# Decoder layer on eight cores: the self-attention's output projection in three passes of split operands

## The chip, the cores and the metric

The kernel runs on all eight cores of one Trainium2 chip, one launch, and the metric is the time in microseconds (us) of the slowest core. There is no exchange between the cores. Each core works on one of two batches and writes 64 of its 256 rows; the self-attention, which every later row needs, is computed for all 256 rows on each core.

## The reference, cut to what matters

One decoder layer, all in float32, with a layer normalisation behind each of three blocks: a causal self-attention with ALiBi slopes (32 heads of 16), a cross-attention to 512 context rows and the 256 rows themselves (32 query heads, 8 key and value heads of 128, RMS norms on queries and keys), and a grouped feed-forward with a permutation of the columns. The change is in the last line of the self-attention, `out @ w_proj`:

```python
qkv = hidden_states @ w_attn + b_attn            # (2, 256, 512) @ (512, 1536)
...
attn = jax.nn.softmax(scores, axis=-1)           # scores: causal, 32 heads of 16
out = jnp.einsum('bhqk,bkhd->bqhd', attn, v).reshape(B, S, HIDDEN)
return out @ w_proj + b_proj                     # w_proj: (512, 512)
...
x = _layernorm(x + _L0_attn_ref(x, ...), axis=-1)
x = _layernorm(x + _L0_xattn_ref(x, ctx_4096, ...), axis=-1)
x = _layernorm(x + _L0_ffn_ref(x, ...), axis=-1)
```

## The kernel before, in words

The program is written engine by engine, with semaphores by hand. One list, `ORDER` (made by `order_of_work`), says in which order every engine takes the steps of the self-attention and the cross-attention; each engine runs through it and does its own share of a step, so a step's place in the list fixes its place in the queue of TensorE (PE), ScalarE (ACT), VectorE (DVE) and GpSimd (POOL) alike. Engines run in order; an instruction that waits holds what is behind it on its engine.

Most products run in three passes (`three_passes`, lines 218 to 220 of the profile): each operand is split into a high half of type float32r (made by a copy on ACT) and a low half (the difference, made on DVE or POOL), and the three products hi·hi, hi·lo and lo·hi are accumulated, each as one float32r matmul. Some products run on plain float32 operands instead; each such matmul is two TensorE records in the profile. The output projection of the self-attention is one of these: step `Y` (line 1130), eight matmuls, sixteen records.

The steps that matter here:

- `E j`: for head j of 32, DVE adds the position bias to the scores and takes the row extreme (line 825), ACT takes the exponential (line 639). `S j`: PE makes the scores of heads j and j+1 (lines 1043, 1046), two heads ahead, once DVE has emptied their banks. `T j`: PE transposes the probabilities (line 1098), DVE copies them out (line 848).
- `R a`, `PV a`: for pair a of head groups (8 heads, a from 0 to 3), DVE and POOL make the reciprocal of the row sums; PE makes the attended values (lines 1106, 1113); ACT copies the reciprocals out of PSUM into `aT[:, a, :]` (line 644); DVE multiplies them by the values (line 851).
- `part (u, i)`, `KV u`: one quarter of unit u of the cross-attention's keys or values, 3 matmuls of 128x512, put between the heads as filling. `KR`, `KT`, `KL`, `VL`: RMS norm (DVE line 861 `k_ms`, POOL lines 553, 555), transposes (line 1120) and the splits of such a unit. `T`, `PV` and `KT` share a ring of two PSUM banks, so each waits until the one before last is emptied.
- `WS (l, i)`: a quarter of staged weights l is split: high half on ACT (line 604), low half on POOL (line 509). The first four loads are split on DVE.
- `Y (j, ends)`: the projection for row tile j, first the three chunks that come from pairs 0 to 2, then (`ends` = 1) the chunk of pair 3.
- `LS`, `LV`, `LX`: residual sum on DVE (line 877), statistics on DVE with the inverse root on POOL (line 522), normalisation on DVE (line 813). `XT j` transposes the normalised rows on PE (line 1136), ACT and DVE split them (lines 680, 884); the units from u = 8 on need them.

Around the change the list reads: `part` of unit 5, `T 30`, `Y (0,0)`, `T 31`, `R 3`, `part (6,2)`, `part (6,3)`, `PV 3`, `part (7,0)`, `part (7,1)`, `Y (0,1)`, `LS 0`, `LV 0`, `LX 0`, `Y (1,0)`, `Y (1,1)`, `LS 1`, `LV 1`, `XT 0`, `part (7,2)`, `part (7,3)`, `LX 1`, `part (8,0)`. DVE makes the low half of `XT 0` behind `LS 1` and `LV 1`, and PE's `part (8,0)` waits for it.

Weights come through four slots of `staged`. A slot is loaded again when `consumed` allows it; the slot of `w_proj` is free when both row tiles of `Y` are done.

Of the kernel before, what the change touches and what calls it, by code (L numbers as in the profile page):

```python
# [65 lines left out]
         + [("O", h) for h in range(4, KVH)])  # L66
SECOND_KEYS, SECOND_VALUES = LOADS.index(("K", 1)), LOADS.index(("V", 1))
SLOTS = 4
SPLITS = [l for l, (what, _) in enumerate(LOADS) if what in ("wv", "wq", "wk", "ctx", "K", "V")]
ON_VECTOR = 4  # L70
RING = (4, 7)

# [1 line left out]
def order_of_work():  # L74
# [20 lines left out]
    for j in range(SA_HEADS):  # L95
        unit_done, before, halves_before, halves = None, made, halves, []
        made = []
        if 2 <= j < 4 * QUAD or j >= 4 * QUAD and j % 2 == 0:
            u, k = parts.pop(0)
            order.append(("part", (u, k)))  # L100
            unit_done = u if k == KT - 1 else None
        if QUAD - AHEAD <= j < SA_HEADS - AHEAD and j % 2 == 0:
            order.append(("S", j + AHEAD))
        order.append(("E", j))
        if j == 1:
            order += [("CS", i) for i in range(KT)] + [("VB", 0)] + [("WS", (LOADS.index(("K", 0)), i)) for i in range(2)]
        elif j in (2, 3):
            order.append(("WS", (LOADS.index(("K", 0)), j)))
        elif j == 4:
            order.append(("XB", 0))  # L110
        if j >= LAG:
            order.append(("T", j - LAG))
        order += [("KR", u) for u in before] + halves_before
        if unit_done is not None:
            order.append(("KV", unit_done))
            if UNITS[unit_done][1] == "K":
                made = [unit_done]
            else:
                halves.append(("VL", unit_done))
        if j in transposed:  # L120
            order.append(("KT", transposed[j]))
            halves.append(("KL", transposed[j]))
        if j >= 2 * QUAD and j % (2 * QUAD) == 1:
            order.append(("R", j // (2 * QUAD) - 1))
        if j >= 2 * QUAD and j % (2 * QUAD) == LAG:
            order.append(("PV", j // (2 * QUAD) - 1))
        if j in (9, 11, 13, 15):
            order.append(("WS", (LOADS.index(("V", 0)), (9, 11, 13, 15).index(j))))
    order += [("part", a) for a in parts] + [("KV", 5), ("part", (6, 0)), ("part", (6, 1)), ("T", SA_HEADS - 2), ("Y", (0, 0)), ("T", SA_HEADS - 1), ("R", PAIRS - 1),
              ("part", (6, 2)), ("part", (6, 3)), ("KV", 6), ("PV", PAIRS - 1), ("part", (7, 0)), ("part", (7, 1)), ("Y", (0, 1)), ("LS", 0), ("LV", 0),  # L130
              ("LX", 0), ("Y", (1, 0)), ("Y", (1, 1)), ("LS", 1), ("LV", 1), ("XT", 0), ("part", (7, 2)), ("part", (7, 3)), ("LX", 1)]

    units((8, 9), (), (), (("KV", 7),), (("XT", 1),), (("SELR", 0),), (), (("SELT", 0),))
# [110 lines left out]
def build(nc, d):  # L244
    with ExitStack() as ctx:
# [30 lines left out]
        with ExitStack() as scope:  # L276
# [6 lines left out]
            with ExitStack() as second:  # L283
                f = Tensors(nc, second)

                q_first = f.sb("q_first", [P, KT, P])
                q_hi, q_lo = f.sb("q_hi", [P, KT, P], F32R), f.sb("q_lo", [P, KT, P], F32R)
                k_first = [f.sb("k_first_even", [P, KT, P]), k_first_odd]
                padded = [f.sb(f"v_{n}", [P, TT, D]) for n in ("even", "odd")]
                kT = [(f.sb(f"kT_{n}_hi", [P, KT, S], F32R), f.sb(f"kT_{n}_lo", [P, KT, S], F32R)) for n in ("even", "odd")]  # L290
                s_sb = f.sb("s_self", [P, QUAD, 3 * P])
                pT_third = f.sb("pT_third", [P, QUAD, 3 * P])
                aT = f.sb("attended", [P, KT, S])

                rinv = f.sb("rinv_self", [P, TT, QUAD, 2, SA_DIM])
            with ExitStack() as third:
# [44 lines left out]
        p_made, rsum_inverted, rinv_made = t.sem("p_made"), t.sem("rsum_inverted"), t.sem("rinv_made")  # L341
        ring_full = {what: t.sem(f"ring_full_{what}") for what in RING_STEPS}
        t_out, att_rinv, att_out = t.sem("transposed_out"), t.sem("attended_rinv"), t.sem("attended_out")
        kv_ps, kg_out, ksq_made = t.sem("kv_ps"), t.sem("kg_out"), t.sem("ksq_made")
        kss_made, kms_made, kinv_made, knrm_made = (t.sem(n) for n in ("kss_made", "kms_made", "kinv_made", "knrm_made"))
        vg_hi, vg_lo, kx_hi, kx_lo = t.sem("vg_hi"), t.sem("vg_lo"), t.sem("kx_hi"), t.sem("kx_lo")
# [25 lines left out]
        def consumed(eng, l):  # L372

            what, h = LOADS[l]
            if l in SPLITS:
                n = SPLITS.index(l)
                if n < ON_VECTOR:
                    eng.wait_ge(lo_vector, KT * (n + 1))
                else:
                    eng.wait_ge(lo_pool, KT * (n + 1 - ON_VECTOR))  # L380
            elif what == "proj":
                eng.wait_ge(y_ps, TT)
            elif what == "Q":
                eng.wait_ge(ring_full["QP"], h + 1)
            else:
                eng.wait_ge(w_ps, h + 1)
# [4 lines left out]

        def split_to(l, i):
            what, _ = LOADS[l]
            if what == "wv":
                return values_weights(i)
            pair = {"wq": (v_hi[:, 0:KT, :], v_lo[:, 0:KT, :]), "wk": (k_hi[:, :, 0:D], k_lo[:, :, 0:D]),
                    "ctx": (cT_hi, cT_lo)}.get(what) or kv_w[what]
# [90 lines left out]
        def _(pool):  # L488
# [17 lines left out]
            def split_lo(l, i):  # L506
                pool.wait_ge(w_his, KT * SPLITS.index(l) + i + 1)
                hi, lo = split_to(l, i)
                nc.gpsimd.tensor_tensor(lo, staged[:, l % SLOTS, i, :], f32(hi), ALU.subtract).then_inc(lo_pool, 1)  # L509

            for v in padded:
                nc.gpsimd.memset(v[:], 0.0).then_inc(zeros, 1)
# [11 lines left out]
            for what, a in ORDER:  # L524
# [23 lines left out]
                elif what == "KR":  # L548
                    n = K_UNITS.index(a)
                    pool.wait_ge(kms_made, n + 1)  # L550
                    if n >= 1:
# [2 lines left out]
                    pool.wait_ge(kinv_made, n + 1)  # L554
                    nc.gpsimd.tensor_tensor(k_rows[:, n % 2], k_rows[:, n % 2], k_inv[:].rearrange("p (h a) -> p h a", a=1)
                                            .to_broadcast([P, GH, HD]), ALU.mult).then_inc(knrm_made, 1)
                elif what == "LV":
                    pool.wait_ge(var_made, a + 1)
                    inverse_root(rstd[:, a:a + 1], var[:, a:a + 1]).then_inc(rstd_made, 1)
# [36 lines left out]
        def _(act):  # L596
            def split_hi(l, i):
# [2 lines left out]
                    act.wait_ge(kv_ps, FIRST_GROUP - 1)  # L600
                elif LOADS[l] == ("V", 1):
                    act.wait_ge(kv_ps, FIRST_GROUP)
                hi = split_to(l, i)[0]
                nc.scalar.activation(hi, as_written(staged[:, l % SLOTS, i, :], hi), ACT.Copy).then_inc(w_his, 1)  # L604

# [22 lines left out]
            for what, a in ORDER:  # L628
# [12 lines left out]
                                             accum_out=rsum[:, c % 4, i, qt:qt + 1]).then_inc(p_made, 1)  # L641
                elif what == "PV":
                    act.wait_ge(ring_full[what], ring_count(what, a))
                    nc.scalar.activation(aT[:, a, :], bank[:, ring_bank(what, a), S:2 * S], ACT.Copy).then_inc(att_rinv, 1)
                elif what == "KV" and UNITS[a][1] == "K":
                    n = K_UNITS.index(a)
                    act.wait_ge(kv_ps, a + 1)
# [86 lines left out]
        def _(dve):  # L734
# [80 lines left out]
            for what, a in ORDER:  # L815
# [32 lines left out]
                    nc.vector.tensor_copy(pT_of[c % 3][:, i, :], bank[:, ring_bank(what, a), 0:3 * P]).then_inc(t_out, 1)  # L848
                elif what == "PV":
                    dve.wait_ge(att_rinv, a + 1)  # L850
                    nc.vector.tensor_tensor(aT[:, a, :], bank[:, ring_bank(what, a), 0:S], aT[:, a, :], ALU.mult).then_inc(att_out, 1)
                elif what == "KR":
                    n = K_UNITS.index(a)
                    dve.wait_ge(ksq_made, n + 1)
# [112 lines left out]
        def _(pe):  # L967
# [118 lines left out]
            for what, a in ORDER:  # L1086
# [35 lines left out]
                elif what == "Y":  # L1122

                    j, ends = a
                    l, w = slot_of("proj", 0)
                    staged_in(pe, l)
                    pe.wait_ge(att_out, PAIRS - 1 + ends)
                    pe.wait_ge(s_out, SA_HEADS)
                    for i in (KT - 1,) if ends else range(KT - 1):
                        last = nc.tensor.matmul(bank[:, j, :], aT[:, i, tokens(j)], w[:, i, :], start=i == 0, stop=i == KT - 1)  # L1130
                    if ends:
                        last.then_inc(y_ps, 1)
                elif what == "XT":
# [173 lines left out]
```

## Time and profile before

| what | us |
|---|---|
| median of 3 runs | 273.45 |
| lowest and highest | 273.02 and 273.79 |
| the profiled execution, its own time | 275.34 |
| its span on the slowest core (core 2) | 272.8 |
| spans of the other seven cores | 269.4 to 270.6 |
| TensorE busy in the span | 252.9 |

The span runs from the first to the last instruction of a core. All rows below are of core 2. In rows of the timeline a number of matmuls of one kind is merged (x6 is six records), and a bracket gives how long the engine was idle before the row and what released it. A matmul's duration holds its drain, so back-to-back matmuls overlap; their rate is read from the starts.

### The profile page before, as it was taken

The page shows a single profiled execution, that of the slowest core. Times are in us where ns is not written, and L with a number is a line of the kernel's source. Part 1 is how long each engine was busy: PE and PEld are TensorE (multiplying, and loading weights), DVE is VectorE, ACT ScalarE, POOL GpSimd, SP SyncE. Part 2 cuts the span into 40 slices and gives each one's busy share as a digit, 9 for nine tenths or more (in the row PEclk, how much of TensorE's full clock was granted, in tenths as well). Part 3 has the DMA queues.
Part 4 walks back from the last instruction along what each step waited for, and adds up shares of the span by engine and source line. Part 5 has one row for each costly group of instructions (what it writes and reads, how often), then busy time and mean ns, then how long its engine had stood idle before and what let it go on. Part 6 is the DMA issues. An engine that isn't in the chain of part 4 may idle for free.

```text
span 272.8 us, 4744 instructions; the slowest of 8 cores (269.4 to 272.8 us)
## 1 busy us (share of the span) xinstructions
PE 252.9 (93%) x1657; PEld 190.9 (70%) x1657; DVE 144.3 (53%) x409; ACT 129.7 (48%) x324; POOL 84.7 (31%) x114
## 2 busy tenths in 40 slices
PE   7999598989798998998999999999999889999991
PEld 7998376766565656476786775888886687756880
DVE  2887647786868345435854632343354817451313
ACT  3785637788767103135775342233442625342220
POOL 5014445544300000315554110333422534560100
PEclk9999869999999999999999999999999979999998
DMA  6989955002200006064374897300002595200000
GB/s 170 295 225 300 203 209 154 2 0 72 85 4 0 1 1 156 0 154 150 81 232 127 187 314 185 115 0 4 0 0 39 106 317 178 94 2 1 2 0 19
DMA packets 17634, 28.55 MB, mean 105 GB/s; under 512 B 3582, under 2 KB 4108, under 8 KB 17612
## 3 DMA queue, kind: packets, MB, share of 16 engines
q1 hardware_dynamic: 17612, 28.26, 37.4%
q8 instruction: 13, 0.21, 0.3%
q14 instruction: 9, 0.07, 0.1%
HBM read 28.12 MB, written 0.13 MB: 104 GB/s over the span
## 4 chain that ended last, share of the span: by engine, by line
PE 57%; issue 7%; DVE 5%; DMA 3%; POOL 1%; ACT 1%; POOLq 0%; SPq 0%; DVEq 0%
PE bank L218 9%; PE bank L220 8%; PE bank L219 8%; PE bank L1160 5%; PE bank L1225 5%; PE bank L1190 5%; PE bank L1198 3%; PE bank L1166 3%; DMA perm_cols_i<-in_perm 3%; PE bank L1130 3%; PE bank L1098 1%; PE bank L1120 1%; PE bank L1106 1%; DVE s_self L825 1%; PE bank L1172 1%
## 5 line engine op out<-in xcount | busy, mean ns | idle before, releaser
L639 ACT ACTIVATE s_self<-s_self,nm_self 128x128 f32<-128x128 f32 x64 | 28.5, 446 | 18.4 <-DVE nm_self L825 17.7
L553 POOL TENSOR_TENSOR k_inv<-k_ms,minus_half 128x4 f32<-128x4 f32 x12 | 12.1, 1011 | 51.9 <-DVE k_ms L861 51.6
L708 ACT ACTIVATE pT_hi<-bank 128x512 fp32r<-128x512 f32 x24 | 13.5, 597 | 28.2 <-PE bank L1198 28.0
L825 DVE CUSTOM_DVE_ANT_0 s_self<-bank,distance 128x128 f32<-128x128 f32 x64 | 19.9, 348 | 0.0
L848 DVE COPY pT_self<-bank 128x384 f32<-128x384 f32 x24 | 13.3, 555 | 11.9 <-PE bank L1098 11.9
L939 DVE TENSOR_TENSOR pT_lo<-bank,pT_hi 128x512 fp32r<-128x512 f32 x24 | 15.7, 683 | 7.0 <-ACT pT_hi L708 7.0
L916 DVE TENSOR_REDUCE x_max<-bank 128x1 f32<-128x768 f32 x16 | 15.2, 953 | 6.2 <-PE bank L1190 6.2
L1098 PE MATMUL bank<-ident,s_self 128*128 128x128 f32 x96 | 16.9, 292 | 1.1 <-ACT s_self L639 0.9
L218 PE MATMUL bank<-wk_hi,cT_hi 128*128 128x512 f32 x32 | 14.9, 467 | 3.1 <-POOL wk_lo L509 3.0
L699 ACT ACTIVATE prob<-bank,x_nm,q_rms 128x768 f32<-128x768 f32 x16 | 15.9, 991 | 3.9 <-DVE x_nm L919 3.8
L667 ACT ACTIVATE v_hi<-bank 128x512 fp32r<-128x512 f32 x12 | 7.1, 594 | 20.9 <-PE bank L220 20.9
L870 DVE SCALAR_TENSOR_TENSOR k_lo<-bank,norm_weights,k_hi 128x512 fp32r<-128x512 f32 x12 | 9.0, 747 | 14.6 <-ACT k_hi L676 14.6
L676 ACT ACTIVATE k_hi<-bank,norm_weights 128x512 fp32r<-128x512 f32 x12 | 8.2, 683 | 16.6 <-PE bank L1120 16.6
L218 PE MATMUL bank<-pT_hi,v_hi 128*128 128x256 f32 x48 | 16.0, 334 | 0.0
L1225 PE MATMUL bank<-staged,oT 128*64 128x512 f32 x64 | 15.4, 603 | 0.6 <-DVE oT L934 0.6
L1160 PE MATMUL bank<-staged,own_T 128*64 128x512 f32 x64 | 15.5, 605 | 0.0
L1098 PEld LDWEIGHTS bank<-ident,s_self 128*128 128x128 f32 x96 | 11.3, 146 | 5.8 <-DVE pT_self L848 1.5
L509 POOL TENSOR_TENSOR wk_lo<-staged,wk_hi 128x512 fp32r<-128x512 f32 x8 | 10.4, 1327 | 13.7 <-ACT wk_hi L604 13.7
L1198 PEld LDWEIGHTS bank<-ident,prob 128*128 128x128 f32 x96 | 10.8, 141 | 5.2 <-issue 3.2
L865 DVE TENSOR_TENSOR v_lo<-bank,v_hi 128x512 fp32r<-128x512 f32 x12 | 8.3, 688 | 10.3 <-ACT v_hi L667 10.3
L219 PE MATMUL bank<-pT_lo,v_hi 128*128 128x256 f32 x48 | 13.7, 285 | 0.0
L220 PE MATMUL bank<-pT_hi,v_lo 128*128 128x256 f32 x48 | 13.7, 285 | 0.0
(235 smaller groups left out, 686.1 us busy)
## 6 DMA issues: line engine op xcount, KB each, us to landing
staged<-in_Wq SPq DMA_DIRECT2D x8, 1024.0 KB, 8.0
staged<-in_Wo SPq DMA_DIRECT2D x8, 1024.0 KB, 9.2
staged<-in_w_attn SPq DMA_DIRECT2D x12, 256.0 KB, 6.6
staged<-in_Wk SPq DMA_DIRECT2D x2, 1024.0 KB, 11.1
staged<-in_Wv SPq DMA_DIRECT2D x2, 1024.0 KB, 12.6
staged<-in_ctxT SPq DMA_DIRECT2D x4, 256.0 KB, 12.2
staged<-in_w_proj SPq DMA_DIRECT2D x1, 1024.0 KB, 16.5
x_rows<-in_x SPq DMA_DIRECT2D x2, 256.0 KB, 3.3
```

The costliest lines, as they stand in the source:

```text
L218: nc.tensor.matmul(out, a_hi, b_hi, start=first, stop=False)
L219: nc.tensor.matmul(out, a_hi, b_lo, start=False, stop=False)
L220: return nc.tensor.matmul(out, a_lo, b_hi, start=False, stop=last)
L639: nc.scalar.activation(s_sb[:, i, b:e], s_sb[:, i, b:e], ACT.Exp, bias=nm[:, c % 2, i, qt:qt + 1], scale=-1.0, accum_out=rsum[:, c % 4, i, ...
L699: nc.scalar.activation(prob[:, n % 4].rearrange("p (a e) -> p a e", a=2), bank[:, 2 * tt:2 * tt + 2, 0:HALF], ACT.Exp, bias=xnm[:, n % 4:n ...
L825: nc.vector.tensor_tensor_reduce(out=s_sb[:, i, b:e], in0=bank[:, i, b:e], in1=rel[:, rel0:S], scale=SLOPES[h], scalar=3e38, op0=ALU.add, ...
L916: nc.vector.reduce_max(mx[:, n % 4:n % 4 + 1], bank[:, 2 * tt:2 * tt + 2, 0:HALF], AX.XY).then_inc(mx_made, 1)
L939: nc.vector.tensor_tensor(pT_lo[:, 2 * p:2 * p + 2, :], bank[:, ring_bank(what, a), :].rearrange("p (a r) -> p a r", a=2), f32(pT_hi[:, 2 ...
L1098: last = nc.tensor.transpose(bank[:, ring_bank(what, a), tokens(j)], s_sb[:, a % QUAD, tokens(j)], ident[:])
L1160: last = nc.tensor.matmul(bank[half * OWN:(half + 1) * OWN, ring_bank(what, a), :], own_T[:, k, :], w[:, k, :], start=i == 0, stop=i == KT ...
L1198: last = nc.tensor.transpose(bank[:, ring_bank(what, a), tokens(kt * XT + tt)], prob[:, (XT * h + tt) % 4, tokens(2 * p + kt)], ident[:])
L1225: last = nc.tensor.matmul(bank[half * OWN:(half + 1) * OWN, 6, :], oT[:, a % 2, g, :], w[:, g, :], start=a == 0 and g < 2, stop=a == KVH - ...
```

## The change

The projection is computed in three passes of high and low halves, as most other products are.

- `w_proj` becomes one of the split loads: four `WS` steps at heads 17, 19, 21 and 23, each a copy of 128x512 on ACT and a subtraction of 128x512 on POOL, into the place that `wv` used at the start (`values_weights`, parts of `v_hi`, `v_lo`, `k_hi`, `k_lo`). The slot of `staged` is free when POOL has done the fourth.
- The attended values of pair a, now in one buffer `aT` of 128x256, get a step `AS a`: a high half on ACT and a low half on POOL, 128x256 each. `AS 0` to `AS 2` are put at heads 12, 20 and 28, two heads after the `PV` step; `AS 3` directly behind `PV 3`.
- `PV a` on ACT waits for the low half of the pair before, as the buffer is one.
- `Y` waits for `att_lo` (POOL) where it waited for `att_out` (DVE), and issues 24 float32r matmuls in place of 8 of float32.
- The scratch space for dynamic DMAs is set to 1024 from 4096.

```diff
-SPLITS = [l for l, (what, _) in enumerate(LOADS) if what in ("wv", "wq", "wk", "ctx", "K", "V")]
+SPLITS = [l for l, (what, _) in enumerate(LOADS) if what in ("wv", "wq", "wk", "ctx", "K", "V", "proj")]
...
+        if j >= 2 * QUAD and j % (2 * QUAD) == LAG + 2:
+            order.append(("AS", j // (2 * QUAD) - 1))
...
+        if j in (17, 19, 21, 23):
+            order.append(("WS", (LOADS.index(("proj", 0)), (17, 19, 21, 23).index(j))))
...
-              ("part", (6, 2)), ("part", (6, 3)), ("KV", 6), ("PV", PAIRS - 1), ("part", (7, 0)), ("part", (7, 1)), ("Y", (0, 1)), ("LS", 0), ("LV", 0),
+              ("part", (6, 2)), ("part", (6, 3)), ("KV", 6), ("PV", PAIRS - 1), ("AS", PAIRS - 1), ("part", (7, 0)), ("part", (7, 1)), ("Y", (0, 1)), ("LS", 0), ("LV", 0),
...
-                aT = f.sb("attended", [P, KT, S])
+                aT = f.sb("attended", [P, S])
+                aT_hi, aT_lo = f.sb("attended_hi", [P, KT, S], F32R), f.sb("attended_lo", [P, KT, S], F32R)
...
-            elif what == "proj":
-                eng.wait_ge(y_ps, TT)
...
+                elif what == "AS":
+                    pool.wait_ge(att_hi, a + 1)
+                    nc.gpsimd.tensor_tensor(aT_lo[:, a, :], aT[:], f32(aT_hi[:, a, :]), ALU.subtract).then_inc(att_lo, 1)
...
+                elif LOADS[l] == ("proj", 0):
+                    act.wait_ge(v_ps, TT)
...
-                    nc.scalar.activation(aT[:, a, :], bank[:, ring_bank(what, a), S:2 * S], ACT.Copy).then_inc(att_rinv, 1)
+                    if a >= 1:
+                        act.wait_ge(att_lo, a)
+                    nc.scalar.activation(aT[:], bank[:, ring_bank(what, a), S:2 * S], ACT.Copy).then_inc(att_rinv, 1)
+                elif what == "AS":
+                    act.wait_ge(att_out, a + 1)
+                    nc.scalar.activation(aT_hi[:, a, :], aT[:], ACT.Copy).then_inc(att_hi, 1)
...
-                    nc.vector.tensor_tensor(aT[:, a, :], bank[:, ring_bank(what, a), 0:S], aT[:, a, :], ALU.mult).then_inc(att_out, 1)
+                    nc.vector.tensor_tensor(aT[:], bank[:, ring_bank(what, a), 0:S], aT[:], ALU.mult).then_inc(att_out, 1)
...
-                    staged_in(pe, l)
-                    pe.wait_ge(att_out, PAIRS - 1 + ends)
+                    pe.wait_ge(lo_pool, KT * (SPLITS.index(l) + 1 - ON_VECTOR))
+                    pe.wait_ge(att_lo, PAIRS - 1 + ends)
                     pe.wait_ge(s_out, SA_HEADS)
                     for i in (KT - 1,) if ends else range(KT - 1):
-                        last = nc.tensor.matmul(bank[:, j, :], aT[:, i, tokens(j)], w[:, i, :], start=i == 0, stop=i == KT - 1)
+                        last = three_passes(nc, bank[:, j, :], aT_hi[:, i, tokens(j)], aT_lo[:, i, tokens(j)], *split_to(l, i),
+                                            i == 0, i == KT - 1)
...
-    nc = bacc.Bacc("TRN2", target_bir_lowering=False, num_devices=1, dynamic_dma_scratch_size=4096)
+    nc = bacc.Bacc("TRN2", target_bir_lowering=False, num_devices=1, dynamic_dma_scratch_size=1024)
```

## Rows read from the trace of the kernel before

**Rows 1.** The page's busy times, share of the span and instructions of each engine.

```profile
PE 252.9 (93%) x1657; PEld 190.9 (70%) x1657; DVE 144.3 (53%) x409; ACT 129.7 (48%) x324; POOL 84.7 (31%) x114
```

**Rows 2.** Two windows: length; PE, PEld, DVE, ACT, POOL busy; PEclk, DMA share, GB/s.

```profile
65.00:79.00 14.00, 12.42 (x124) 8.93 (x122) 11.35 (x51) 10.04 (x38) 2.89 (x6) 1.00 0.26 77
...
97.30:104.30 7.00, 6.31 (x21) 3.18 (x20) 4.58 (x10) 1.20 (x2) 1.10 (x2) 1.00 0.11 20
```

**Rows 3.** TensorE in order of time, from the first `Y` to unit 8.

```profile
89.85 2.74 PE L1130 MATMUL bank<-staged,attended 128*128 128x512 f32 x6
92.42 0.49 PE L1098 MATMUL bank<-ident,s_self 128*128 128x128 f32 x3
...
97.35 4.45 PE L1130 MATMUL bank<-staged,attended 128*128 128x512 f32 x10
101.64 0.60 PE L1136 MATMUL bank<-ident,x_rows 128*128 128x128 f32 x4
...
104.36 0.47 PE L218 MATMUL bank<-wk_hi,xT_hi 128*128 128x512 f32 x1 [0.75 <-issue]
104.67 0.39 PE L219 MATMUL bank<-wk_lo,xT_hi 128*128 128x512 f32 x1
...
107.00 0.40 PE L220 MATMUL bank<-wk_hi,xT_lo 128*128 128x512 f32 x1
```

**Rows 4.** VectorE in order of time, from the last attended values to `xT_lo`.

```profile
96.57 0.43 DVE L851 TENSOR_TENSOR attended<-bank,attended 128x256 f32<-128x256 f32 x1 [0.90 <-ACT attended L644]
98.40 0.69 DVE L877 TENSOR_TENSOR x_rows<-bank,x_rows 128x512 f32<-128x512 f32 x1 [1.41 <-PE bank L1130]
...
100.89 0.55 DVE L813 TENSOR_SCALAR x_rows<-x_rows,mv,rstd 128x512 f32<-128x512 f32 x1 [0.67 <-POOL rstd L522]
101.84 0.69 DVE L877 TENSOR_TENSOR x_rows<-bank,x_rows 128x512 f32<-128x512 f32 x1 [0.40 <-PE bank L1130]
...
103.58 0.68 DVE L884 TENSOR_TENSOR xT_lo<-bank,xT_hi 128x512 fp32r<-128x512 f32 x1
```

**Rows 5.** TensorE in order of time: three waits between the heads.

```profile
61.27 0.49 PE L1043 MATMUL bank<-k_first_even,q_first 32*128 32x128 f32 x4 [0.93 <-DVE nm_self L825]
...
63.02 0.63 PE L1120 MATMUL bank<-ident,k_rows 128*128 128x128 f32 x4 [0.42 <-POOL k_rows L555]
...
86.38 0.52 PE L1098 MATMUL bank<-ident,s_self 128*128 128x128 f32 x3 [0.50 <-ACT s_self L639]
```

**Rows 6.** ScalarE in order of time: a split, exponentials of heads 10, 18, 20, 29, reciprocals.

```profile
50.10 0.61 ACT L604 ACTIVATE wv_hi<-staged 128x512 fp32r<-128x512 f32 x1
50.62 0.39 ACT L639 ACTIVATE s_self<-s_self,nm_self 128x128 f32<-128x128 f32 x1
...
65.97 0.40 ACT L639 ACTIVATE s_self<-s_self,nm_self 128x128 f32<-128x128 f32 x1 [0.73 <-DVE nm_self L825]
...
71.32 0.40 ACT L639 ACTIVATE s_self<-s_self,nm_self 128x128 f32<-128x128 f32 x1 [0.88 <-DVE nm_self L825]
...
85.03 0.18 ACT L639 ACTIVATION_READ_ACCUMULATOR s_self<-s_self,nm_self 128x1 f32 x1
85.25 0.40 ACT L639 ACTIVATE s_self<-s_self,nm_self 128x128 f32<-128x128 f32 x1
...
96.15 0.38 ACT L644 ACTIVATE attended<-bank 128x256 f32<-128x256 f32 x1 [1.21 <-PE bank L1113]
```

**Rows 7.** GpSimd in order of time: the third quarter of the value weights.

```profile
59.34 1.30 POOL L509 TENSOR_TENSOR wv_lo<-staged,wv_hi 128x512 fp32r<-128x512 f32 x1 [2.70 <-ACT wv_hi L604]
```

**Rows 8.** VectorE in order of time, between the heads.

```profile
59.84 0.83 DVE L861 TENSOR_SCALAR k_ms<-k_ss 128x4 f32<-128x4 f32 x1
...
70.47 0.17 DVE L861 TENSOR_SCALAR k_ms<-k_ss 128x4 f32<-128x4 f32 x1
...
75.34 0.74 DVE L870 SCALAR_TENSOR_TENSOR k_lo<-bank,norm_weights,k_hi 128x512 fp32r<-128x512 f32 x1
...
78.31 0.24 DVE L838 RECIPROCAL rsum_inv<-rsum_self 128x16 f32<-128x16 f32 x1
```

More of the change, by code:

```diff
@@ L343, in build @@
         t_out, att_rinv, att_out = t.sem("transposed_out"), t.sem("attended_rinv"), t.sem("attended_out")
+        att_hi, att_lo = t.sem("attended_hi"), t.sem("attended_lo")
         kv_ps, kg_out, ksq_made = t.sem("kv_ps"), t.sem("kg_out"), t.sem("ksq_made")
@@ L393, in split_to @@
             what, _ = LOADS[l]
-            if what == "wv":
+            if what in ("wv", "proj"):
                 return values_weights(i)
@@ L508, in split_lo @@
                 hi, lo = split_to(l, i)
-                nc.gpsimd.tensor_tensor(lo, staged[:, l % SLOTS, i, :], f32(hi), ALU.subtract).then_inc(lo_pool, 1)
+                nc.gpsimd.tensor_tensor(lo, as_written(staged[:, l % SLOTS, i, :], lo), as_written(f32(hi), lo), ALU.subtract)\
+                    .then_inc(lo_pool, 1)
             for v in padded:
@@ L1124, in _ @@
                     j, ends = a
-                    l, w = slot_of("proj", 0)
-                    staged_in(pe, l)
-                    pe.wait_ge(att_out, PAIRS - 1 + ends)
+                    l = LOADS.index(("proj", 0))
+                    pe.wait_ge(lo_pool, KT * (SPLITS.index(l) + 1 - ON_VECTOR))
+                    pe.wait_ge(att_lo, PAIRS - 1 + ends)
                     pe.wait_ge(s_out, SA_HEADS)
                     for i in (KT - 1,) if ends else range(KT - 1):
-                        last = nc.tensor.matmul(bank[:, j, :], aT[:, i, tokens(j)], w[:, i, :], start=i == 0, stop=i == KT - 1)
+                        last = three_passes(nc, bank[:, j, :], aT_hi[:, i, tokens(j)], aT_lo[:, i, tokens(j)], *split_to(l, i),
+                                            i == 0, i == KT - 1)
                     if ends:
```

## The prediction, made before the changed kernel ran

> **What bounds the kernel now.** I read the page first. TensorE is busy 93% of the span, the other engines some half of it or less [rows 1]. So time saved or lost on TensorE's queue counts, unless a wait on that queue swallows it. Next the windows: the granted clock of the two stages that the change touches is 1.00, the upper of TensorE's two levels, 2.4 GHz [rows 2], so durations there can be compared as they stand. Then TensorE in order of time around `Y` [rows 3]: the first six records start at 89.85 and the next step starts at 92.42; the other ten run from 97.35 to 101.64; then unit 8 starts at 104.36 after 0.75 us of idleness. The reader should see that TensorE has no gap ahead of either half of `Y`, but one behind it. VectorE's rows explain that gap [rows 4]: the residual sum of row tile 1 starts at 101.84, the statistics follow, and only behind them, at 103.58, comes `xT_lo`, which unit 8 needs. VectorE had stood idle for 0.40 us before 101.84, waiting for TensorE. So what sets the start of unit 8 is the end of `Y (1,1)` at the moment, with VectorE's own queue 0.40 us behind it.
>
> Last, the heads stage. TensorE is not full there: it waits for VectorE at 61.27, for GpSimd at 63.02, for ScalarE at 86.38 [rows 5]. These are places where a small delay of another engine passes to TensorE at once.
>
> **What the change removes.** Sixteen records with starts 0.43 us apart (from 89.85 to 92.42 for six; from 97.35 to 101.64 for ten), 6.86 us of TensorE's queue. **What it puts in their place.** 24 float32r matmuls of 128x512. Their spacing is 0.233 us (ten intervals from 104.67 to 107.00), and 0.31 us for the first one after float32 work (104.36 to 104.67) [rows 3]. That makes 0.31 + 23 x 0.233 = 5.67 us, 1.19 us less, in two parts: `Y (0,0)` goes from 2.57 to 0.31 + 8 x 0.233 = 2.17, so -0.40; the rest would go from 4.29 to 15 x 0.233 = 3.50, so -0.79.
>
> The Trainium skill ("TensorE: Matmul & The Clock Gate", section "Back-to-back issue gap") gives N/2.4 + 2.5 ns for a matmul of N columns, 0.216 us for 512; by it `Y (0,0)` would take some 0.15 us less again. The trace shows 0.233 us with a weight load for each matmul, so the row is used.
>
> **The second half of Y waits for the low half of pair 3.** VectorE's product ends at 96.57 + 0.43 = 97.00 [rows 4]. Behind it now stand a copy on ScalarE (128x256 took 0.38 [rows 6], from PSUM) and a subtraction on GpSimd. No GpSimd operation of this shape is in the trace; 128x512 took 1.30 [rows 7]. Its cost lies between 0.50 (less than half) and 1.30 (no cheaper than the larger one); I take 0.70, half plus a little fixed cost, as it is the same operation on half the columns. Hand-overs: about 0.09 from ScalarE to GpSimd, 0.15 from GpSimd to TensorE. 97.00 + 0.09 + 0.38 + 0.09 + 0.70 + 0.15 = 98.4, where TensorE is ready at 97.35: a new stall of 1.05 us, more than the 0.79 saved behind it. What it delays: `Y (0,1)` is three matmuls, the third starts at 98.87 and ends 0.40 later, 99.27; the residual sum of tile 0 starts at 99.30, not at 98.40 (+0.90). Statistics, root and `LX 0` follow with unchanged durations: `LX 0` at 101.79 for 100.89, ending at 102.34. `Y (1,1)` ends at 98.4 + 11 x 0.233 + 0.40 = 101.4, now ahead of VectorE. So VectorE's queue sets `LS 1`: 102.28 for 101.84, and `xT_lo` and unit 8 move by the same **+0.44**. The 0.40 us of idleness on VectorE absorbed half the delay, and the 0.79 us saved on TensorE turn into idleness ahead of `XT 0`. Bounds for this term: GpSimd at 0.50 gives +0.24; at 1.30, +1.04.
>
> **What is added between the heads.** ScalarE gets four `WS` copies; one costs 0.52 of its queue (50.10 to 50.62) [rows 6]. It also gets three `AS` copies, 0.38 long and by the same overlap 0.29 of its queue. The copies at heads 17 and 19 fall into idleness of 0.73 and 0.88 before heads 18 and 20 [rows 6]: nothing. The others:
>
> - `AS 0` (head 12). ScalarE has no gap there, so all until the split of `wv` at head 13 move by 0.29, and GpSimd's subtraction starts at 59.63 for 59.34. VectorE's `k_ms` took 0.83 us for four columns at 59.84, where the same took 0.17 at 70.47 [rows 8]; it ended at 60.67, right where GpSimd's operation ended (60.64) [rows 7]. So it stood until GpSimd was done, and moves with it. The scores at 61.27 wait for VectorE right behind it, and the transposes at 63.02 for GpSimd [rows 5]: **+0.29**. If the 0.29 were swallowed: 0.
> - `AS 1` and the `WS` at 21 and 23. Heads 21 and 22 on ScalarE slide by 0.2 and 0.6; `k_hi` is late by 0.6, VectorE's `k_lo` starts at 75.58 for 75.34 [rows 8], and the ring of two banks hands about 0.15 on to `T 22`, VectorE's copy, head 25 and the next scores: **+0.15** (0 to 0.45).
> - `AS 2` (head 28) stands ahead of head 29's exponentials at 85.25 [rows 6], for which TensorE waits at 86.38 [rows 5]. ScalarE's row for head 28 begins its last 0.18 us at 85.03, so the queue is free for the next at about 85.12, 0.13 before, and 0.29 are added: **+0.18** (0 to 0.29).
>
> GpSimd's four subtractions of 1.30 and three of about 0.70 lie in a stage where it is busy 2.89 of 14.00 us [rows 2]; nothing but its own later steps is queued behind them. By order of the list the last `WS` ends near 78.5, just before VectorE's reciprocal of `R 2` (78.31, moved to 78.75). The slot of `w_proj` comes free some 23 us earlier, and the next load of query weights goes out then; that load is used long after in both cases: nothing. The scratch size touches no transfer that shows: nothing.
>
> **Sum.** +0.29 + 0.15 + 0.18 - 0.40 + 0.44 = +0.66 us, at the start of unit 8. Behind it TensorE works without a gap to its next wait, and all that follows starts from it, so I let the shift go through to the end. The profiled execution would go from 275.34 (span 272.8) to 276.0; it lies 1.9 us above the median of the runs, so the forecast is taken from the median: 273.45 + 0.66 = **274.1 us**. With all terms at their low ends (0, 0, 0, -0.55, +0.24) the sum is -0.3, with all at the high ends (0.29, 0.45, 0.29, -0.30, +1.04) +1.8: 273.1 to 275.2. A change under 0.3% (0.82 us) is about what a measurement of this kernel can't tell from none.
>
> **Rivals.**
>
> 1. *The delays between the heads vanish* in the waits that are there anyway, and only `Y` counts: -0.40 + 0.44, 273.5. For it: TensorE has slack in that stage. Against: the waits at 61.27, 63.02 and 86.38 are on TensorE itself. Chance 0.17.
> 2. *Faster: the low half is in time.* If copy and subtraction of pair 3 together took 0.3 us or less, `Y (0,1)` would start unhindered; then `Y (1,1)` would end 0.9 earlier or more, VectorE's 0.40 of idleness and another 0.2 would go, and `Y (0,0)` adds its 0.40: -1.0, 272.4. It decides once the last pair's two steps fit under TensorE's 0.35 us between VectorE's product and 97.35. Against: the ScalarE copy alone takes 0.38. A head stage that regroups favourably would land there too. Chance 0.13.
> 3. *ScalarE becomes the bound of the heads stage*, and each added operation counts in full: 4 x 0.52 + 3 x 0.29 = 2.95, with -0.40 and +0.44: 276.4. For it: its 10.04 of 14.00 us [rows 2]. Against: the idleness at heads 18 and 20. Chance 0.08.
> 4. *GpSimd's added work blocks VectorE*, as it blocked `k_ms`: the last `WS` overlaps the reciprocal of `R 2` instead of ending 0.2 us before it, which holds VectorE up to 1.3 us ahead of head 26; or the subtraction of pair 3 takes as long as a large one. Either adds some 0.6 to 1.0 to my sum: 274.9. It decides if the fourth `WS` slides by 0.3 us or more. Chance 0.17. The Trainium skill ("SBUF — State Buffer", section "Who interferes with whom") names tensor_scalar and copies within SBUF among what shares a port pair with GpSimd, one waiting out the other; the `k_ms` row agrees, for a reciprocal no row here shows it.
>
> My own case has 0.45. Of it somewhat more than half lies within 0.3%. With rival 1 inside the bound, 2 faster, and 3 and 4 slower: faster 0.13, same 0.45, slower 0.42. The range takes in most of rivals 1 and 4 and the bounds of the terms: 272.8 to 275.3; my own case's range is 273.6 to 274.8.
>
> **What would show it.** In the changed profile: 24 records of `Y` with starts 0.233 apart; ahead of its second half TensorE idle for about 1.05 us with GpSimd's `attended_lo` as releaser, and that operation at 0.70; VectorE without idleness before the residual sum of tile 1; TensorE idle before `XT 0`. From the end of `PV 3`'s matmuls to unit 8 it should take about 0.45 longer. Between the heads: scores behind `k_ms` 0.29 later, unit 5's end 0.6 later in all, `Y (0,0)` then 2.2 long. The prediction falls if GpSimd's subtraction of 128x256 is far from 0.70, if the shift at `Y (0,0)` is below 0.2 or above 1, or if a later wait takes the shift back.

## The result and the profile after

The changed kernel took 274.70 us, the kernel before 273.77 (medians of 20 runs each). The ratio is 1.0037, interval 1.0019 to 1.0054: 1.0 us slower, between 0.5 and 1.5. A second set on another chip, below, gave 1.0025 (0.9999 to 1.0050). The prediction had 274.1 in a range of 272.8 to 275.3; it gave 0.45 to a change within 0.3% and 0.42 to "slower", and the first ratio lies just beyond 0.3%, the second just within. One run of the 20 of each kernel (300.68 and 302.09 us) stands far above the rest, that of the changed kernel with a mean clock of 0.81 to 0.87 on the cores of one die; ratios and tables leave such runs out.

In the profiled execution after, the slowest core is core 0, with 2.9 us lost at one place to the lower clock; it says little of the change. The rows of the kernel before are of its slowest core too, core 2, and it lost 3.1 us behind unit 8, outside the change: a load came late to GpSimd, TensorE waited 1.86 us for GpSimd's `x_inv`, and right behind that wait the clock was 0.50. Rows of GpSimd and TensorE, and a window with length, busy times of PE, PEld, DVE, ACT, POOL, granted clock, share and rate of the DMAs:

```profile
214.41 0.61 POOL L578 CAST perm_row<-perm_row_i 128x512 f32<-128x512 int32 x1 [7.18 <-DMA perm_cols_i<-in_perm]
```

```profile
219.06 0.54 PE L1204 MATMUL bank<-ident,x_inv 128*128 128x128 f32 x2 [1.86 <-POOL x_inv L546]
```

```profile
220.00:222.00 2.00, 2.00 (x12) 2.00 (x11) 0.00 (x0) 1.00 (x3) 0.00 (x0) 0.50 1.02 294
```

In the stretches compared below its clock is 1.00. So the rows after are of core 1, whose clock is 1.00 from 40 us to 200 us, and distances between steps are compared, not times from the start. TensorE around `Y`, in order of time (start, duration, idleness in brackets), answers to [rows 3]:

```profile
90.08 0.48 PE L222 MATMUL bank<-v_hi,attended_hi 128*128 128x512 f32 x1
90.40 0.39 PE L223 MATMUL bank<-k_hi,attended_hi 128*128 128x512 f32 x1
...
92.24 0.49 PE L1113 MATMUL bank<-ident,s_self 128*128 128x128 f32 x3
...
98.14 0.47 PE L222 MATMUL bank<-v_lo,attended_hi 128*128 128x512 f32 x1 [0.83 <-issue]
98.45 0.40 PE L223 MATMUL bank<-k_lo,attended_hi 128*128 128x512 f32 x1
98.69 0.40 PE L224 MATMUL bank<-v_lo,attended_lo 128*128 128x512 f32 x1
...
101.49 0.39 PE L224 MATMUL bank<-v_lo,attended_lo 128*128 128x512 f32 x1
102.31 0.63 PE L1152 MATMUL bank<-ident,x_rows 128*128 128x128 f32 x4 [0.43 <-DVE x_rows L828]
...
104.59 0.47 PE L222 MATMUL bank<-wk_hi,xT_hi 128*128 128x512 f32 x1 [0.26 <-issue]
```

`Y (0,0)` takes 2.16 us up to the next transposes, where it took 2.57. Ahead of `Y (0,1)` there is a new gap, 0.83 us from the end of the matmul before (1.0 us if one counts from where the next start was due), and ahead of `XT 0` another, 0.43. The profile writes "issue" where no wait that it sees ended just then; the low half ends 0.10 us earlier, on GpSimd (97.32 + 0.72). The other of these two rows, a split of the value weights, is the one that `k_ms` waits for further down:

```profile
59.44 1.29 POOL L513 TENSOR_TENSOR wv_lo<-staged,wv_hi 128x512 fp32r<-128x512 f32 x1 [1.82 <-ACT wv_hi L614]
...
97.32 0.72 POOL L564 TENSOR_TENSOR attended_lo<-attended,attended_hi 128x256 fp32r<-128x256 f32 x1 [3.18 <-ACT attended_hi L659]
```

VectorE answers to [rows 4]:

```profile
96.37 0.42 DVE L866 TENSOR_TENSOR attended<-bank,attended 128x256 f32<-128x256 f32 x1 [0.90 <-ACT attended L656]
99.12 0.69 DVE L892 TENSOR_TENSOR x_rows<-bank,x_rows 128x512 f32<-128x512 f32 x1 [2.33 <-PE bank L224]
101.61 0.55 DVE L828 TENSOR_SCALAR x_rows<-x_rows,mv,rstd 128x512 f32<-128x512 f32 x1 [0.66 <-POOL rstd L527]
102.07 0.69 DVE L892 TENSOR_TENSOR x_rows<-bank,x_rows 128x512 f32<-128x512 f32 x1
103.81 0.68 DVE L899 TENSOR_TENSOR xT_lo<-bank,xT_hi 128x512 fp32r<-128x512 f32 x1
```

The residual sum of tile 1 (102.07) has no bracket any more: VectorE comes to it straight from the normalisation. Between the heads, answering to [rows 5] and [rows 8]: TensorE's wait for VectorE, and `k_ms`, which stood until GpSimd's operation of 59.44 was done.

```profile
57.09 0.49 PE L1058 MATMUL bank<-k_first_even,q_first 32*128 32x128 f32 x4
61.36 0.49 PE L1058 MATMUL bank<-k_first_even,q_first 32*128 32x128 f32 x4 [1.23 <-DVE nm_self L840]
```

```profile
59.63 1.13 DVE L876 TENSOR_SCALAR k_ms<-k_ss 128x4 f32<-128x4 f32 x1
```

The fourth split of `w_proj` on GpSimd and VectorE's reciprocal, which the prediction's fourth rival had colliding, pass each other by 0.16 us, and the reciprocal keeps its 0.24:

```profile
77.03 1.29 POOL L513 TENSOR_TENSOR k_lo<-staged,v_lo 128x512 fp32r<-128x512 f32 x1 [0.92 <-ACT v_lo L614]
```

```profile
78.48 0.24 DVE L853 RECIPROCAL rsum_inv<-rsum_self 128x16 f32<-128x16 f32 x1
```

Distances read from TensorE's rows, in us. The other cores whose clock is 1.00 there agree within 0.06; only in the last row cores 6 and 2 of the kernel before have 165.7 and 168.4, both with a wait for `x_inv`:

| stretch | before | after | measured | forecast |
|---|---|---|---|---|
| scores of heads 16, 17 to those of 18, 19 | 3.97 | 4.27 | +0.30 | +0.29 |
| scores of 26, 27 to those of 28, 29 | 2.52 | 2.60 | +0.08 | +0.15 |
| scores of 30, 31 to the transposes of head 30 | 6.94 | 7.08 | +0.14 | +0.18 |
| transposes of head 30 to the end of `PV 3` | 6.60 | 6.07 | -0.53 | -0.40 |
| end of `PV 3` to unit 8 | 8.24 | 8.68 | +0.44 | +0.44 |
| scores of heads 16, 17 to unit 8 | 47.06 | 47.52 | +0.46 | +0.66 |
| unit 8 to the end of the span | 165.3 | 165.3 | 0 | 0 |

### The profile page after: what moved, and what is told of

The parts are those of the page before. It is cut to its first block, busy times and chain, and to the rows that moved or that the text cites. A ratio compares the mean times of both kernels' runs of the same rounds, so it can differ in the third digit from the quotient of the medians.

```text
span 272.7 us, 4783 instructions; the slowest of 8 cores (269.1 to 272.7 us)
## 1 busy us (share of the span) xinstructions
PE 252.2 (92%) x1665; PEld 191.2 (70%) x1665; DVE 144.7 (53%) x409; ACT 132.8 (49%) x332; POOL 92.2 (34%) x122
## 4 chain that ended last, share of the span: by engine, by line
PE 64%; DVE 13%; issue 10%; ACT 5%; POOL 3%; DMA 3%; SPq 2%; POOLq 0%; DVEq 0%; ACTq 0%
PE bank L222 10%; PE bank L224 9%; PE bank L223 9%; PE bank L1241 5%; PE bank L1206 5%; PE bank L1176 5%; PE bank L1214 3%; PE bank L1113 3%; DMA staged<-in_w_attn 3%; PE bank L1182 3%; PE bank L1121 3%; DVE x_max L931 2%; PE bank L1135 2%; PE bank L1058 2%; DVE s_self L840 1%
## 5 line engine op out<-in xcount | busy, mean ns | idle before, releaser
L551 POOL COPY x_inv<-xsum_inv 128x128 f32<-128x128 f32 x16 | 4.6, 293 | 28.3 <-DVE xsum_inv L942 28.3
L222 PE MATMUL bank<-wv_hi,cT_hi 128*128 128x512 f32 x32 | 13.6, 424 | 0.1
```

The costliest lines, as they stand in the source:

```text
L222: nc.tensor.matmul(out, a_hi, b_hi, start=first, stop=False)
```

## The experiments

Theory A is the chain of the prediction: three small delays between the heads and a stall behind `PV 3` against what the faster matmuls save. It makes 0.46 us by the table, where the first measurement gave 1.0. Theory B was formed on the profile after: of eight cores, two had fallen to a low clock behind the wait at 61 us, which the change lengthens from 0.93 to 1.23 us: the longer wait would make more cores fall, or fall for longer. Theory C puts the whole loss into the projection and the normalisation behind it. These rows are of core 0 of the changed kernel; the windows read as above.

```profile
61.27 0.49 PE L1058 MATMUL bank<-k_first_even,q_first 32*128 32x128 f32 x4 [1.23 <-DVE nm_self L840]
...
64.29 0.63 PE L223 MATMUL bank<-wk_lo,cT_hi 128*128 128x512 f32 x1
```

```profile
61.00:67.00 6.00, 5.30 (x35) 3.98 (x36) 4.22 (x19) 5.41 (x20) 4.50 (x6) 0.73 0.21 75
67.00:71.00 4.00, 4.00 (x41) 2.34 (x40) 0.56 (x1) 1.31 (x4) 0.36 (x1) 0.55 0.49 157
```

A matmul that takes 0.39 at the upper level (2.4 GHz) takes 0.63 near the lower one (1.2 GHz), and the core loses 0.7 us up to 65 and 2.2 more up to 72. As the time is that of the slowest of eight cores, one such core can set it. Since every run lists spans and mean clocks of all its cores, the tables give the median span of a core, the mean of the slowest core's span, and the share of cores with a mean clock of 0.976 or lower. This share is a rough count of the falls at 61 us: of ten such cores in the profiled executions seven fell there and three between 40 and 50 us, and two cores that fell at 61 us kept a mean of 0.979 and 0.980. Each experiment's ratio is to the kernel before on its own chip, so numbers in us are compared within a set only.

**First set**

As behind PV. The splits of pairs 0 to 2 stand directly behind their `PV`:

```diff
-        if j >= 2 * QUAD and j % (2 * QUAD) == LAG + 2:
             order.append(("AS", j // (2 * QUAD) - 1))
```

> The changed kernel with the splits of the attended values of pairs 0 to 2 directly behind their PV step, where ScalarE is idle for about a microsecond, and not two heads later. Theory A (delay chain): the 0.29 at the k_ms place, some 0.1 behind head 21 and 0.15 ahead of head 29 go away, so 0.5 to 0.6 us less than the changed kernel, about the time of the kernel before (ratio to it 1.000 to 1.002); scores of heads 18 and 19 start 3.97 us behind those of heads 16 and 17, as before the change. Theory B (clock): most of the loss is that more cores fall to the lower clock behind the longer idleness at about 61 us; then it goes away too, and with it the cores at a low clock between 62 and 72 us. Theory C (the loss lies in the projection and the normalisation behind it): ratio stays at 1.003 to 1.004.

Weights only:

```diff
+SPLITS = [... "K", "V", "proj")]
+        if j in (17, 19, 21, 23):
+            order.append(("WS", (LOADS.index(("proj", 0)), (17, 19, 21, 23).index(j))))
```

> The kernel before, plus only the four splits of w_proj at heads 17, 19, 21 and 23 (their result is not used, the projection stays in float32). Theory A: the copies at 17 and 19 fall into idleness, those at 21 and 23 cost at most 0.1 together: ratio to before 0.999 to 1.001. Rival (ScalarE bound, each copy counts with 0.52): +2.1 us, ratio 1.0075. Theory B expects nothing, as the place at 61 us lies ahead of all four.

Copy at 12:

```diff
+        if j == 12:
+            order.append(("DUMMY", 0))
...
+                    nc.scalar.activation(spare[:], aT[:, 0, :], ACT.Copy).then_inc(spare_made, 1)
```

> The kernel before, plus only one ScalarE copy of 128x256 at head 12, where the change puts the first split of the attended values; its result is not used. Theory A: the scores of heads 18 and 19 start 4.27 us behind those of 16 and 17 where it was 3.97, and nothing else moves: +0.3 us, ratio 1.001. Theory B: the idleness of TensorE there grows to 1.2 us and more cores fall to the lower clock behind it, at 1.3 to 2.8 us each: +0.5 to +1.5 us in the slowest core, ratio 1.002 to 1.005. If the delay is swallowed, neither.

Last low on vector:

```diff
+                elif what == "AS" and a == PAIRS - 1:
+                    dve.wait_ge(att_hi, a + 1)
+                    nc.vector.tensor_tensor(aT_lo[:, a, :], aT[:], f32(aT_hi[:, a, :]), ALU.subtract).then_inc(att_lo3, 1)
```

> The changed kernel with the low half of the last pair made by VectorE (idle there) in place of GpSimd. 0.72 us and a slower hand-over become about 0.42, so the stall of TensorE ahead of the second half of Y shrinks by 0.35 us and unit 8 starts 0.35 earlier behind PV 3. Theory A and C: 0.3 to 0.4 us less than the changed kernel, ratio to before 1.002 to 1.003. Theory B: the time of the slowest core still follows the clock drops, which this leaves alone.

| kernel | ratio (interval) | median core | mean slowest | clock 0.976 or lower |
|---|---|---|---|---|
| before, same chip | 1 | 269.90 | 271.58 | 0.18 |
| as behind PV | 0.9993 (0.9977 to 1.0010) | 269.80 | 271.53 | 0.22 |
| weights only | 1.0019 (1.0001 to 1.0037) | 269.90 | 271.93 | 0.17 |
| copy at 12 | 1.0035 (1.0015 to 1.0055) | 270.20 | 272.34 | 0.17 |
| last low on vector | 1.0030 (1.0007 to 1.0052) | 270.30 | 272.54 | 0.25 |

The one copy at head 12 alone does what the change does at the place: the scores follow after 4.27 for 3.97, and nothing else in the stretch moves; here the two rows of TensorE on core 1.

```profile
57.30 0.49 PE L1049 MATMUL bank<-k_first_even,q_first 32*128 32x128 f32 x4
61.57 0.49 PE L1049 MATMUL bank<-k_first_even,q_first 32*128 32x128 f32 x4 [1.22 <-DVE nm_self L831]
```

Its median core is 0.3 us slower, as theory A has it, while its ratio lies higher, 1.0015 at the least. Moving the splits behind `PV` takes away exactly the three delays between the heads: 3.97 and 2.52 again, 6.9 up to the transposes of head 30, and 46.95 to 47.02 from the scores of heads 16, 17 to unit 8, where the kernel before has 47.06. There ScalarE waits for the product and is back 0.19 us before the next exponentials may start. Two of its rows, core 0:

```profile
53.16 0.42 ACT L658 ACTIVATE attended_hi<-attended 128x256 fp32r<-128x256 f32 x1 [0.49 <-DVE attended L865]
53.77 0.40 ACT L648 ACTIVATE s_self<-s_self,nm_self 128x128 f32<-128x128 f32 x1 [0.19 <-DVE nm_self L839]
```

Theory C has fallen. The weights' splits alone move no step (all distances as before, the median core too); the rival in which ScalarE is the bound has fallen, and what the ratio (1.0019, 0.999 to 1.001 expected) shows beyond that isn't explained by a row. The last low half on VectorE took 0.42 for 0.72, but TensorE started 0.26 after its end where it starts 0.10 after GpSimd's. Rows of VectorE and of TensorE, core 1:

```profile
97.93 0.42 DVE L870 TENSOR_TENSOR attended_lo<-attended,attended_hi 128x256 fp32r<-128x256 f32 x1 [0.48 <-ACT attended_hi L660]
```

```profile
98.61 0.47 PE L222 MATMUL bank<-v_lo,attended_hi 128*128 128x512 f32 x1 [0.64 <-DVE attended_lo L870]
```

From `PV 3` to unit 8 it takes 8.49 for 8.68: 0.19 gained, not the 0.35 expected. The share of cores at a low clock is no higher with the long wait (0.17, 0.25) than with the short one (0.18, 0.22, 0.17), so theory B in its first form, more fallen cores through the change, has no support here. Nor is the slowest core always a fallen one: in the profiled execution of the copy at head 12 no core fell, and the slowest, core 4, was late at the start (scores of heads 16, 17 at 58.16 us, 56.44 to 57.75 on the others) and took 166.3 us behind unit 8, at a clock of 1.00 but with 1.1 us of waiting for `x_inv`.

**Second set**

wv at 14:

```diff
-        if j in (9, 11, 13, 15):
+        if j in (9, 11, 14, 15):
```

> The changed kernel with one step moved by one head: the split of the third quarter of the value weights at head 14, behind GpSimd's norm of unit 2, and not at head 13. Then GpSimd is free when VectorE comes to k_ms at about 59.6 us. Theory A (k_ms waits for GpSimd and holds the scores behind it): k_ms takes 0.17 us again, the scores of heads 18 and 19 start at least 0.9 us earlier behind those of 16 and 17 (3.3 to 3.4 for 4.27), the typical core is some 0.9 us faster than in the changed kernel, ratio to before 1.000. Rival (GpSimd's operation only happens to end there): k_ms stays slow and nothing is gained.

Busy at 18 (its four matmuls compute nothing that is used):

```diff
+                if j == 18:
+                    pe.wait_ge(kg_out, 3)
+                    keep_busy(5, ident[:], 4)
```

> The changed kernel with four float32 matmuls of 128x128 on TensorE into a free bank, 1.1 us in all, inside its idleness of 1.23 us ahead of the scores of heads 18 and 19. Theory A: no step moves, the typical core and the time stay as in the changed kernel (ratio 1.0037). Theory B (what the slowest core loses beyond the 0.5 us of the chain comes from the lower clock behind this idleness): fewer cores at 0.976 or lower than the 0.20 of the changed kernel, and the slowest core gains 0.5 us: ratio 1.002.

Combined (as behind PV, last low on vector, wv at 14):

> Three edits together on the changed kernel: splits of the attended values directly behind PV, the last low half on VectorE, the value weights' third quarter at head 14. By theory A the terms add: -0.5, -0.2 and about -0.7 from the changed kernel's median, so 273.3 where before has 273.75, ratio 0.998 (0.996 to 1.000).

Combined reordered:

```diff
-  ("AS", PAIRS - 1), ("part", (7, 0)), ("part", (7, 1)), ("Y", (0, 1)), ("LS", 0), ("LV", 0),
-  ("LX", 0), ("Y", (1, 0)), ("Y", (1, 1)), ("LS", 1), ("LV", 1), ("XT", 0), ...
+  ("AS", PAIRS - 1), ("Y", (1, 0)), ("Y", (0, 1)), ("Y", (1, 1)), ("LS", 0), ("LV", 0), ("LS", 1),
+  ("LX", 0), ("LV", 1), ("part", (7, 0)), ("part", (7, 1)), ("XT", 0), ...
```

> The combined kernel with the steps around the normalisation put in another order: Y (1,0) ahead of Y (0,1), so that it fills TensorE's stall, both residual sums made before the first normalisation (the second falls into VectorE's wait for GpSimd's root), and unit 7's first half behind. From the end of PV 3 to unit 8 it should take 8.2 us where the combined kernel takes 8.5: 0.3 us less, ratio to before 0.997.

| kernel | ratio (interval) | median core | mean slowest | clock 0.976 or lower |
|---|---|---|---|---|
| before, same chip | 1 | 269.50 | 270.85 | 0.17 |
| wv at 14 | 0.9958 (0.9933 to 0.9983) | 268.80 | 269.97 | 0.05 |
| busy at 18 | 1.0001 (0.9976 to 1.0025) | 269.90 | 271.33 | 0.06 |
| combined | 0.9960 (0.9936 to 0.9985) | 268.60 | 269.99 | 0.03 |
| combined reordered | 0.9932 (0.9909 to 0.9954) | 268.20 | 269.39 | 0.01 |

With the split moved by one head, `k_ms` took its short time. Here VectorE and TensorE on core 0:

```profile
59.10 0.17 DVE L876 TENSOR_SCALAR k_ms<-k_ss 128x4 f32<-128x4 f32 x1
```

```profile
56.56 0.49 PE L1058 MATMUL bank<-k_first_even,q_first 32*128 32x128 f32 x4
59.92 0.49 PE L1058 MATMUL bank<-k_first_even,q_first 32*128 32x128 f32 x4 [0.32 <-DVE nm_self L840]
```

3.36 us for 4.27: the wait on GpSimd is shown. The Trainium skill ("SBUF — State Buffer", section "Who interferes with whom") names tensor_scalar among the operations that can take the port pair shared with GpSimd; whichever of the two comes first then blocks the other for its whole instruction. The 0.17, 0.83 and 1.13 us for the same four columns agree with it. The ratio of 0.9958, where 1.000 was expected, is 1.1 us less than before; the steps give 0.5 of it (46.53 for 47.06 from the scores of heads 16, 17 to unit 8), and the share of cores at a low clock fell to 0.05 with it. The filled idleness (TensorE on core 0) moved no step, the scores still followed after 4.27:

```profile
59.54 1.05 PE L997 MATMUL bank<-ident 128*128 128x128 f32 x8
60.93 0.49 PE L1061 MATMUL bank<-k_first_even,q_first 32*128 32x128 f32 x4 [0.34 <-DVE nm_self L840]
```

Yet the share of cores at a low clock fell to 0.06 and the ratio to 1.0001. The profiled executions say the same more directly: in the seven kernels that keep the wait of 0.93 or 1.23 us, 9 of 56 cores have a clock below 1.00 between 61 and 67 us; in the six that fill or shorten it, none of 48. So this low clock does come from the idleness ahead of these scores; the question is whether that is a cost of the change or of both kernels. The combined kernel, expected at 0.998, and the reordered one, at 0.997, came out lower still (0.9960 and 0.9932), with a share of 0.03 and 0.01. From `PV 3` to unit 8 they take 8.48 and 8.29 us.

**Third set**

> The changed kernel itself, beside the two below on one chip, as the measure for them. Theory A and B: ratio to before 1.003 to 1.004 again, the typical core 0.5 to 0.7 us slower than that of before, about one core in five with a mean clock of 0.976 or lower.

The same filler, and the same one-head move, in the kernel before:

> The kernel before, with four float32 matmuls of 128x128 (1.1 us) in TensorE's idleness of 0.93 us ahead of the scores of heads 18 and 19, so these move by 0.2 us at most. Theory B: the place costs the kernel before something too, as 17 to 18 of 100 of its cores have a mean clock of 0.976 or lower; that share falls to about 6 of 100 and the time falls by 0.2 to 0.5 us in spite of the 0.2 added: ratio 0.998 to 0.999. Rival (the low clock matters only with the longer idleness of the change): ratio 1.000 to 1.001.

> The kernel before with only the split of the value weights' third quarter moved to head 14. Theory A: k_ms takes 0.17 us for 0.83, the scores of heads 18 and 19 follow 3.36 us behind those of 16 and 17 for 3.97, the typical core gains 0.6 us and the slowest up to 1 us: ratio 0.997. It also prices the three passes without the delays beside them: the combined kernel had 0.996 and, reordered, 0.993; if this one is at 0.997, the three passes of the combined kernel are worth 0.1 to 0.3 us.

| kernel | ratio (interval) | median core | mean slowest | clock 0.976 or lower |
|---|---|---|---|---|
| before, same chip | 1 | 269.50 | 271.08 | 0.20 |
| changed again | 1.0025 (0.9999 to 1.0050) | 269.95 | 271.73 | 0.20 |
| before, busy at 18 | 0.9975 (0.9955 to 0.9995) | 269.40 | 270.51 | 0.03 |
| before, wv at 14 | 0.9948 (0.9931 to 0.9965) | 268.80 | 269.88 | 0.00 |

In the kernel before, too, the filler moved no step (3.97 us, core 0), and the moved split gave `k_ms` its 0.17 us back and the scores after 3.36:

```profile
57.09 0.49 PE L1046 MATMUL bank<-k_first_even,q_first 32*128 32x128 f32 x4
...
59.96 1.05 PE L982 MATMUL bank<-ident 128*128 128x128 f32 x8
61.06 0.49 PE L1046 MATMUL bank<-k_first_even,q_first 32*128 32x128 f32 x4
```

```profile
57.11 0.49 PE L1043 MATMUL bank<-k_first_even,q_first 32*128 32x128 f32 x4
...
60.47 0.49 PE L1043 MATMUL bank<-k_first_even,q_first 32*128 32x128 f32 x4 [0.32 <-DVE nm_self L825]
```

```profile
59.65 0.17 DVE L861 TENSOR_SCALAR k_ms<-k_ss 128x4 f32<-128x4 f32 x1
```

So the low clock costs the kernel before something too. With the filler the changed kernel has 1.0001 (second set) and the kernel before 0.9975 (third set), a difference of 0.0026, though on two chips; without it, it is 0.0025. My rival for the third set, that it matters only with the longer wait, has fallen. What is left is the chain: the median core is 0.45 us slower, the table above says 0.46. The larger 1.0037 of the first measurement and the 1.0035 of the copy at head 12 reach down to 0.5 and 0.4 us with their intervals.

One part of theory B stays open, that a fallen core loses more behind the longer wait. In the profiled executions all four cores that fell behind the wait of 0.93 lost 1.3 us; of the five that fell behind 1.23 two lost 2.9, core 0 of above and core 2 of the changed kernel's second one:

```profile
61.00:67.00 6.00, 5.58 (x40) 3.93 (x40) 3.62 (x18) 5.67 (x21) 4.21 (x6) 0.68 0.36 111
67.00:71.00 4.00, 4.00 (x40) 2.39 (x36) 0.90 (x3) 0.94 (x2) 0.00 (x0) 0.63 0.28 104
```

In the first set 11 of 160 cores with the long wait were 2.5 us or more above the median core of their kernel, and 8 of 440 with the short one; in the third set 3 of 96 and none of 152. That may be what the slowest core loses beyond the chain; these counts are small, and no experiment separates it.

## Why the prediction was right

- *What bounds.* TensorE's rows set the stretch, and VectorE's queue took over behind `Y`: the bracket of 0.40 ahead of the second residual sum [rows 4] is gone after. Right.
- *The price of the matmuls.* 0.233 us apart, 0.31 for the first: 101.49 - 98.14 is 3.35 for 14 intervals, 0.31 + 13 x 0.233 = 3.34. `Y (0,0)` took 2.16 for 2.17 forecast. The row's 0.233 was right. The Trainium skill ("TensorE: Matmul & The Clock Gate", section "Back-to-back issue gap") gives 0.216 us for 512 columns, and the measurement decides. The rule for the 0.31 was too narrow: it came also behind a mere stall (98.14 to 98.45), not only behind float32 work. And the step from the transposes into `Y`, 0.33 before, shrank to 0.24, so the stretch gave 0.53 for the 0.40 forecast. This term was mis-sized.
- *The stall.* GpSimd's 128x256 took 0.72 for 0.70 estimated as half of 1.30 [rows 7]. The residual sum of tile 0 came 0.93 later behind `PV 3` (0.90 forecast), the second 0.44 later (0.44), unit 8 0.44 later (0.44). One sum on the way was wrong: behind the stall stand 15 matmuls, so the last starts 14 and not 11 intervals after the first, and `Y (1,1)` would have ended at 98.4 + 14 x 0.233 + 0.40 = 102.1 and not at 101.4, only 0.2 ahead of VectorE's 102.28. The rows show just this margin, the end at 101.88 and the residual sum at 102.07. VectorE's queue did set `LS 1`, but by 0.2 us, and a slightly longer stretch of matmuls would have changed the term; that it didn't is luck. So the 0.79 us saved behind the stall were not all idleness: they kept TensorE just ahead of VectorE, and 0.59 us, counted from where the next start was due (the bracket's 0.43 and the drain), stand idle ahead of `XT 0`.
- *Between the heads.* Head 12: 0.30 for 0.29, through `k_ms` as said, and the moved split showed it. Heads 21 to 23: 0.08 for 0.15, and not by the way forecast: the prediction had the splits of the weights at 21 and 23 and `AS 1` delay it together, but the weights' splits alone move nothing (2.52), nor do they with `AS 1` behind `PV` (2.52). So `AS 1` is needed for the 0.08; whether it suffices wasn't tried. Head 28: 0.14 for 0.18. Why both came out smaller than forecast no row shows.
- *The sum.* 0.66 forecast, 0.46 in the rows, 0.45 in the median core of the third set; 1.0 (0.5 to 1.5) in the first ratio. The rows behind unit 8 are unchanged, so the shift went through. The sum lies between rows and first ratio partly by luck: its terms are 0.20 too large by the rows, and it has none for what the slowest core loses beyond them. For its bounds of -0.55 and -0.30 of `Y (0,0)` the prediction names no row.
- *The rivals.* ScalarE as the bound fell with the weights' splits, the head stage that swallows the delays with the 3.97 that became 4.27. The collision of the last `WS` with the reciprocal missed by 0.16 us, forecast at 0.2.
- *Missed.* The place where the delay of head 12 arrives is also the one where about one core in six falls to the lower clock, at 1.2 to 2.9 us for that core. The prediction took the clock as 1.00 from two windows of a single core [rows 2], neither of which holds the wait at 61 us; core 5 of the kernel before had it too (0.72 between 61 and 67 us). It did not decide the sign, but filling the wait was worth 0.6 us of the slowest core in the kernel before, more than any term of the sum.

## What to carry to other kernels

A faster operand form on the busiest engine pays only if the preparation of its operands isn't on the path. Here two more steps behind the last product (0.42 and 0.72 us) took back all but 0.09 us of what the cheaper matmuls gave, and the splits between the heads, put where ScalarE had no gap, cost 0.52 on top; directly behind the product, where ScalarE waits anyway, they cost nothing. Other work, here `Y (1,0)`, belongs in front of the wait. When a short VectorE operation shows several times its usual duration, look at what GpSimd runs at that moment; moving one GpSimd step by one head was worth 0.9 us in the changed kernel and 0.6 in the one before by the rows, more than the whole change cost. The combined and reordered kernel, three passes kept, has the lowest ratio, 0.9932 (0.9909 to 0.9954). Beside the kernel before with only the split moved, 0.9948 (0.9931 to 0.9965) on another chip, that isn't a sure difference. By the rows from the scores of heads 16, 17 to unit 8 it is 45.9 us for 46.4, and 46.1 for the combined kernel in the old order: 0.3 us for the three passes, 0.2 for the order. What the order alone brings to the kernel before wasn't tried.

## What the runs showed of the hardware

- TensorE's granted clock fell behind waits of 0.93 or 1.23 us in an otherwise dense stage, on 9 of 56 cores of the profiled executions. With 1.05 us of matmuls inside the wait it fell on none of 16, the share of cores with a mean clock of 0.976 or lower went to 0.03 and 0.06 from 0.20, and in the kernel before the slowest core came down by 0.6 us, with no step moved.
- A VectorE operation on four columns took 0.17, 0.83 or 1.13 us, by how long GpSimd's subtraction had still to run.
- TensorE followed GpSimd's semaphore after 0.10 us and VectorE's after 0.26 us, so the engine that is faster by 0.30 us brought 0.19.
